# Linear attention of a fused tower: 128-row products replaced by products in 32x32 parts of TensorE, in a new order of the stages

## What was changed

Queries are made transposed (`qT`, and `qaT` scaled by g4 with g2 added, by ScalarE with values for each partition), so that no queries are spread and no VectorE transposes are made. Keys are not spread either: each step has 32 products of a 32x32 part of TensorE for the states, with keys taken directly from `kv` as weights and 256 columns of values, and 32 products of 32x32 with 128 columns for the queries. The masks and the product S1*S2 work on all four banks at once. `s12` is no longer masked by itself. Tiles 0 and 1 go through the attention (steps 0 to 3) before the keys and values of tiles 2 and 3 are made; the output layer, router and feed-forward of the first pair stand between, and partly within, steps 4 to 7. Buffers and PSUM banks are placed anew, zeroing of `kx` and `qx` is gone, some small operations move, and the transposes and products that only kept TensorE active before the spiral stage (`stay_warm(psA, 20)`, `stay_warm_tiled(2)`) are gone.

```diff
-            def spread_keys(t):                       # ScalarE
...
-                for r in range(4):
-                    last = nc.scalar.activation(kx[rr, t % 2, :, :, r, :], kk[rr], ACT.Copy)
+            def q_out(pr):
...
+                for hh in range(DH):
+                    ps = psB[:, 1, 2 * P * hh:2 * P * (hh + 1)]
+                    nc.scalar.activation(qT[:, hh, cols], ps, ACT.Identity, bias=vec('L0_attn_bq', hh)).then_inc(q_made, 1)
+                    nc.scalar.activation(qaT[:, hh, cols], ps, ACT.Identity, scale=g_col[:, 0, hh:hh + 1],
+                                         bias=g_col[:, 1, hh:hh + 1]).then_inc(q_made, 1)
-            def s1_step(n):
...
-                head_masked(s12[:, n % 2, :], psA[:, 0, :], mask_head64).then_inc(s1_masked, 1)
-            def mix_step(n):
-                act.wait_ge(smix_done, n + 1)
-                head_masked(smix[:, n % 2, :], psB[:, 0, :], mask_head).then_inc(smix_masked, 1)
+            def smix_step(n):
+                if n >= 2:
+                    act.wait_ge(y_done, n - 1)
+                act.wait_ge(s_done, n + 1)
+                d = s1mix[:, n % 2].rearrange("p r (b m e) -> p r b m e", b=8, m=2)
+                ps = step_banks(n)[:, :, 0:2 * P].rearrange("p r (b m e) -> p r b m e", b=8, m=2)
+                for m in range(2):
+                    last = nc.scalar.activation(d[:, :, :, m, :], ps[:, :, :, m, :], ACT.Copy, scale=mask_head[:, m:m + 1])
+                last.then_inc(smix_masked, 1)
...
-            def spread_queries(n):                    # VectorE
...
-                for dst, src in ((qx, q_tok), (qax, qa_tok)):
-                    for r in range(4):
-                        last = V.transpose(dst[rr, 4 * hh:4 * hh + 4, r, :], ...)
+            def s12_step(n):
+                dve.wait_ge(smix_masked, n + 1)
+                if n >= 2:
+                    dve.wait_ge(y_done, n - 1)
+                V.scalar_tensor_tensor(out=s12[:, n % 2], in0=s1mix[:, n % 2, :, 0:P], scalar=1.0 / (NB * NB), in1=step_banks(n)[:, :, 2 * P:3 * P],
+                                       op0=ALU.mult, op1=ALU.mult).then_inc(s12_made, 1)
...
+            s12_step(0)                               # VectorE's order
+            normalise(LN_ATTN, 1, h, u)
+            s12_step(1)
+            own_sequence(0)
+            s12_step(2)
+            own_sequence(1)
+            s12_step(3)
+            own_sequence(2)
+            own_sequence(3)
+            y_stats(0)
...
+            router_select(0)
+            s12_step(4)
+            ffn_residual(0)
+            s12_step(5)
+            own_sequence(4)
+            u_norm(0)
+            s12_step(6)
+            own_sequence(5)
+            l1_norm(0)
+            s12_step(7)
+            own_sequence(6)
+            own_sequence(7)
...
+            def s_step(n):                            # TensorE
...
+                else:
+                    pe.wait_ge(y_made, n - 1)
+                for w in range(2):
+                    for r in range(4):
+                        rr = slice(32 * r, 32 * r + 32)
+                        for g in range(4):
+                            f = slice(hh * P + 32 * g, hh * P + 32 * g + 32)
+                            last = M(step_banks(n)[32 * g:32 * g + 32, r, w * P:(w + 2) * P].rearrange("p (s b i) -> p s b i", s=2, b=4),
+                                     kv[rr, t, 2 * D * w:2 * D * w + D][:, f], vx[t % 2][rr, 2 * w:2 * w + 2, :, f],
+                                     start=(w == 0), stop=(w == 1), skip_group_check=True)
+                last.then_inc(s_done, 1)
...
+                for m, (q, s) in enumerate(((qT, smix), (qaT, s12))):      # in query_step
+                    for r in range(4):
+                        for g in range(4):
+                            gg = slice(32 * g, 32 * g + 32)
+                            last = M(step_banks(n)[32 * r:32 * r + 32, g, 3 * P:4 * P],
+                                     q[gg, hh, t * P + 32 * r:t * P + 32 * r + 32], s[gg, n % 2, r, :], start=(m == 0), stop=(m == 1))
...
+            queries(0)                                # TensorE's order
+            keys_values(0)
+            keys_values(1)
+            value_sums(0)
+            value_sums(1)
+            for n in range(STEPS // 2):
+                s_step(n)
+                if n >= 1:
+                    query_step(n - 1)
+            query_step(STEPS // 2 - 1)
...
+            attn_T(1)
...
+            queries(1)
+            after_ln_T(T_WO, 0, y, ln_out[0], LN_Y)
+            keys_values(2)
...
+            wo_linear(0)
+            value_sums(2)
+            keys_values(3)
+            after_ln_T(T_FFN, 0, h, h1_made, 1)
+            value_sums(3)
+            ffn_linear(0)
+            score_linear(0)
...
+            for n in range(STEPS // 2, STEPS):
                 s_step(n)
...
+                if n > STEPS // 2:
                     query_step(n - 1)
+            pe.wait_ge(y_made, STEPS - 1)
+            after_ln_T(T_SPIRAL, 0, y, un_made, 1)
             query_step(STEPS - 1)
-
-            stay_warm(psA[:, 0, :], 20)
-            after_ln_T(T_SPIRAL, 0, y, un_made, 1)
-            stay_warm_tiled(2)
             pe.wait_ge(diag_made, DH)
             spiral_filter(0)
```

More of the change, by code:

```diff
@@ L242, in kv_bank, with bank, sum_bank, T_bank @@
         def kv_bank(t, j):
-            return psA[:, 2 * ((t + 1) % 2) + j, :]
+            return (((psA, 2), (psA, 3)), ((psA, 0), (psA, 1)), ((psB, 0), (psA, 0)), ((psA, 1), (psA, 2)))[t][j]
+        def bank(which):
+            return which[0][:, which[1], :]
+        def sum_bank(t):
+            return bank(((psB, 0), (psB, 3), (psA, 3), (psA, 3))[t])
+        def T_bank(st, pr):
+            return bank({(T_WO, 0): (psB, 3), (T_FFN, 0): (psB, 3), (T_SPIRAL, 0): (psA, 0)}.get((st, pr), (psB, 2 + pr)))
+        def wo_bank(pr):
+            return bank(((psB, 1), (psA, 3))[pr])
+        def ffn_bank(pr):
+            return bank(((psB, 2), (psA, 3))[pr])
+        def step_banks(n):
+            return psB if (n % 2 == 0) == (n < STEPS // 2) else psA
         def wT_quad(n):
@@ L412, in _ @@
[L412 to L429, removed]
@@ L437, in _ @@
[L437 to L444, removed]
@@ L445, in _, with filter_powers, low, top @@
-            last.then_inc(last_rep, 1)
+            def filter_powers():
+                pool.wait_ge(decay_made, 1)
+                pool.wait_ge(mag_inverse, 1)
+                nc.gpsimd.memset(pw[:, 0, 0, :], 1.0)
+                nc.gpsimd.memset(pw[:, 1, 0, :], 0.0)
+                step(nc.gpsimd.tensor_tensor(out=mag[:, 4, :], in0=mag[:, 2, :], in1=mag[:, 5, :], op=ALU.mult))
+                nc.gpsimd.tensor_tensor(out=pw[:, 0, 1, :], in0=both('L1_attn_phazor_re'), in1=mag[:, 4, :], op=ALU.mult)
+                step(nc.gpsimd.tensor_tensor(out=pw[:, 1, 1, :], in0=both('L1_attn_phazor_im'), in1=mag[:, 4, :], op=ALU.mult))
+                for m in (1, 2, 4):
+                    def low(ri):
+                        return pw[:, ri, 1:m + 1, :]
+                    def top(ri):
+                        return pw[:, ri, m:m + 1, :].to_broadcast([P, m, DH])
+                    nc.gpsimd.tensor_tensor(out=pt[:, 0, 0:m, :], in0=low(0), in1=top(0), op=ALU.mult)
+                    nc.gpsimd.tensor_tensor(out=pt[:, 1, 0:m, :], in0=low(1), in1=top(1), op=ALU.mult)
+                    nc.gpsimd.tensor_tensor(out=pt[:, 2, 0:m, :], in0=low(0), in1=top(1), op=ALU.mult)
+                    step(nc.gpsimd.tensor_tensor(out=pt[:, 3, 0:m, :], in0=low(1), in1=top(0), op=ALU.mult))
+                    nc.gpsimd.tensor_tensor(out=pw[:, 0, m + 1:2 * m + 1, :], in0=pt[:, 0, 0:m, :], in1=pt[:, 1, 0:m, :], op=ALU.subtract)
+                    step(nc.gpsimd.tensor_tensor(out=pw[:, 1, m + 1:2 * m + 1, :], in0=pt[:, 2, 0:m, :], in1=pt[:, 3, 0:m, :], op=ALU.add))
+                def colb(name):
+                    return both(name).unsqueeze(1).to_broadcast([P, NB, DH])
+                nc.gpsimd.tensor_tensor(out=pt[:, 0, :, :], in0=pw[:, 0, 0:NB, :], in1=colb('L1_attn_phazor_init_re'), op=ALU.mult)
+                nc.gpsimd.tensor_tensor(out=pt[:, 1, :, :], in0=pw[:, 1, 0:NB, :], in1=colb('L1_attn_phazor_init_im'), op=ALU.mult)
+                nc.gpsimd.tensor_tensor(out=pt[:, 2, :, :], in0=pw[:, 0, 1:NB + 1, :], in1=colb('L1_attn_last_conv_re'), op=ALU.mult)
+                step(nc.gpsimd.tensor_tensor(out=pt[:, 3, :, :], in0=pw[:, 1, 1:NB + 1, :], in1=colb('L1_attn_last_conv_im'), op=ALU.mult))
+                nc.gpsimd.tensor_tensor(out=filt[:, :, :], in0=pt[:, 0, :, :], in1=pt[:, 1, :, :], op=ALU.subtract)
+                nc.gpsimd.tensor_tensor(out=lastf[:, :, :], in0=pt[:, 2, :, :], in1=pt[:, 3, :, :], op=ALU.subtract).then_inc(filt_made, 1)
@@ L447, in row2, with last_rows @@
+            def last_rows():
+                pool.wait_ge(small_T, 10)
+                pool.wait_ge(filt_made, 1)
+                for dh in range(DH):
```

(206 more changed lines are left out.)

250 lines of the change are left out of this document (72 added, 178 removed).

## The program it belongs to

```python
def attention(x, ...):                    # per sequence: n = 8 tokens, 16 heads of d = 16
    q, k1, k2, v1, v2 = (heads(x + x @ W.T + b) for W, b in ...)
    S1 = einsum('bhnd,bhne->bhde', k1, v1) / n
    S2 = einsum('bhnd,bhne->bhde', k2, v2) / n
    v1m, v2m = v1.mean(axis=2), v2.mean(axis=2)
    S12 = S1 * S2
    out = (q @ S1 * v2m) * g1 + S12.sum(axis=2) * g2 + (q @ S2 * v1m) * g3 + (q @ S12) * g4
    return layernorm(out) @ Wo.T + bo
h = h + attention(layernorm(h)); h = h + routed_ffn(layernorm(h)); h = h + spiral_mlp(layernorm(h)); h = h + last(layernorm(h))
```

## Where the time went without the edit

| what | value |
|---|---|
| time, median of 3 runs | 252.81 us (252.26 to 253.75) |
| the profiled execution's own time | 252.29 us |
| its span in the profile | 250.6 us |
| mean granted TensorE clock | 0.991 of full speed |
| PE busy | 230.5 us (92%), 1438 instructions |
| PEld busy | 200.7 us (80%) |
| DVE busy | 175.2 us (70%), 366 instructions |
| ACT busy | 118.0 us (47%) |
| POOL busy | 66.5 us (27%) |
| chain that ended last, by engine | PE 46%, DVE 31%, DMA 11%, ACT 6%, issue 5% |

### One profiled run, no edit

How to read it: one execution, slowest core, us unless ns; L and a number is a source line. 1 busy time by engine, 2 the same in 40 slices (tenths; PEclk the granted TensorE clock), 3 DMA queues, 4 the chain that set the end, 5 groups by cost and what they waited for, 6 DMA issues and landing times.

```text
span 250.6 us, 3792 instructions
## 1 busy us (share of the span) xinstructions
PE 230.5 (92%) x1438; PEld 200.7 (80%) x1438; DVE 175.2 (70%) x366; ACT 118.0 (47%) x217; POOL 66.5 (27%) x115
## 2 busy tenths in 40 slices
PE   6879999899999999589898998999999899998993
PEld 6779998788888888464457998989897678897882
DVE  1406975999999999979558778788888546233214
ACT  1433685283192592301960476760752287216411
POOL 5000070000000008830992397910003200322011
PEclk9979999999999999999999999999999999999999
DMA  7999999999709100000000000000000000000101
GB/s 254 278 249 337 228 215 312 226 242 214 217 9 308 30 0 0 1 3 0 0 0 0 3 1 0 3 0 3 1 3 0 1 3 0 0 3 0 42 0 42
DMA packets 8695, 20.20 MB, mean 81 GB/s; under 512 B 1239, under 2 KB 6630, under 8 KB 7143
## 3 DMA queue, kind: packets, MB, share of 16 engines
q1 hardware_dynamic: 8647, 19.96, 30.0%
q10 hardware_dynamic: 30, 0.02, 0.0%
HBM read 19.44 MB, written 0.52 MB: 80 GB/s over the span
## 4 chain that ended last, share of the span: by engine, by line
PE 46%; DVE 31%; DMA 11%; ACT 6%; issue 5%; SPq 0%; ACTq 0%; DVEq 0%
PE psA L1267 7%; DMA diag_space<-in_x 6%; DMA region_x<-in_x 5%; PE psB L1255 4%; PE psA L1500 4%; PE psA L1426 4%; DVE comb L976 4%; DVE kx L820 4%; PE psA L1378 3%; DVE region_raw L806 3%; DVE kx L806 3%; PE psB L1426 3%; PE psA L1604 3%; PE psA L1403 3%; PE psA L1517 3%
## 5 line engine op out<-in xcount | busy, mean ns | idle before, releaser
L1267 PE MATMUL psA<-region_wT,region_xT 128*128 128x256 f32 x256 | 60.5, 380 | 0.0
L1267 PEld LDWEIGHTS psA<-region_wT,region_xT 128*128 128x128 f32 x256 | 46.4, 191 | 5.1
L820 DVE TENSOR_TENSOR kx<-region_xT 128x1024 f32<-128x1024 f32 x16 | 19.0, 1219 | 12.7 <-ACT region_xT L536 12.7
L536 ACT ACTIVATE region_xT<-psB 128x512 f32<-128x512 f32 (+3 forms) x36 | 18.0, 545 | 20.2 <-PE psB L1255 20.2
L976 DVE STREAM_TRANSPOSE comb<-region_wT 32x128 f32<-32x128 f32 x64 | 19.3, 302 | 0.8
L407 POOL MEMSET kx<- 128x1024 f32 x4 | 3.6, 954 | 58.8 <-DVE comb L839 58.8
L549 ACT ACTIVATE region_raw<-region_raw 128x2048 f32<-128x2048 f32 x8 | 15.3, 1912 | 6.2 <-DVE region_raw L854 6.2
L854 DVE SCALAR_TENSOR_TENSOR region_raw<-blocksum,region_xT 128x2048 f32<-128x2048 f32 x8 | 18.0, 2286 | 0.2
L806 DVE TENSOR_TENSOR region_raw<-region_raw 128x2048 f32<-128x2048 f32 (+2 forms) x12 | 17.2, 1434 | 0.3
L1255 PE MATMUL psB<-ident,region_x 128*128 128x128 f32 x96 | 14.8, 297 | 2.7 <-DMA region_x<-in_x 2.7
L1255 PEld LDWEIGHTS psB<-ident,region_x 128*128 128x128 f32 x96 | 13.0, 155 | 4.4 <-DMA region_x<-in_x 2.9
(11 more groups left out here) (196 smaller groups left out, 467.9 us busy)
## 6 DMA issues: line engine op xcount, KB each, us to landing
region_x<-in_x SPq DMA_DIRECT2D x5, 1024.0 KB, 16.1
region_raw<-in_L_tok_conv_w SPq DMA_DIRECT2D x4, 1024.0 KB, 12.7
diag_space<-in_x SPq DMA_DIRECT2D x2, 1024.0 KB, 20.1
region_x<-in_L_attn_w SPq DMA_DIRECT2D x2, 1024.0 KB, 6.3
region_x<-in_x SPq DMA_DIRECT2D x1, 960.0 KB
proj_space<-in_L_tok_proj_w SPq DMA_DIRECT2D x1, 768.0 KB, 15.7
region_raw<-in_L_attn_Wk SPq DMA_DIRECT2D x2, 256.0 KB, 9.2
region_raw<-in_L_attn_Wv SPq DMA_DIRECT2D x2, 256.0 KB, 9.4
```

Of the source, the lines that this page charges most:

```text
L536: last = nc.scalar.activation(dst[:, g0:g1, :, 0:n1], src[:, g0:g1, :, 0:n1], ACT.Copy)
L820: made = tree(V.tensor_tensor(out=buf[:, 4 * half:4 * half + 4, :], in0=xT[:, i % 2, k:k + 4, :], in1=xT[:, i % 2, k + 4:k + 8, :], op=op))
L1267: last = M(psA[:, i % 2, 0:D], xT[:, i % 2, 2 * q + k, dh * P:(dh + 1) * P], wT[:, 2 * q + k, dh, :], start=(q == 0 and k == 0 and dh == 0 ...
```

## Measured

Run time went up by 1.4%.

The changed kernel took 256.19 us (median of 4 runs, 256.02 to 258.06) against 253.03 us for the kernel before (now 4 runs): ratio 1.0142, interval 1.0086 to 1.0198, so it is slower, by less than 2%. In the profiled execution the span is 254.5 us instead of 250.6, and the mean granted TensorE clock is 0.925 instead of 0.991. TensorE is busy for 211.4 us instead of 230.5, VectorE for 161.8 instead of 175.2: work was removed from both engines, and yet the kernel became slower.

The account below looks back on a forecast made before the run. It took a loop of about 4.9 us through TensorE, ScalarE and VectorE to bound the steps. The filter starts 6.5 us earlier: 252.8 less 6.5 is 246.3, plus 0.7 for missed waits, 247 us; range 241.5 to 254.

Parts of the forecast that it names:

- The removed work is off the path: Attention steps: most of TensorE's work and VectorE's transposes go, yet the steps gain only about 0.5 us each.
- a loop through three engines: Attention steps: states 1.2, two masks 1.45, S1*S2 0.69, previous step's four operations 1.5; about 4.9 us with semaphore delays.
- own sequence: VectorE, attention loop: the previous step's four operations of 0.35 us (1.5), after which the next states may start.
- The clock stays at full: TensorE in steps and filter: likeliest case without the halved clock, states 1.2 us and queries 1.1 us, 247 us in all.
- the strongest way to a slower kernel: TensorE's clock halves: products cost 1.1 us more per loop, filter and tile 2 keys up to twice; 256 us, slower 0.18.
- the sum: Attention loop: the addition giving about 4.9 us, with 1.2 us for the states with 256 columns.
- VectorE's operations keep the durations of the kernel before: VectorE in the new order: durations based on the kernel before, such as S1*S2 0.69 us and four operations of 0.35.
- Step 0 starts at 123 us, the filter at 184: Walk through the new order: steps 0 to 3 from 123 to 143 us, steps 4 to 7 up to 184.
- Behind the filter the work is unchanged: After the first spiral filter starts: unchanged work, so the earlier start comes off the 252.8 us total.
- The saving itself: Start of the spiral filter: 6.5 us earlier than the 190.67 us of the kernel before.

## Looking back

### Why the prediction was wrong

The forecast was 247 us (241.5 to 254), faster; measured were 256.19 us, slower by 1.4%. The main cause is TensorE's clock: in the new steps TensorE waits for ScalarE and VectorE in every loop, its granted clock falls to half for much of them (0.50 from 135 to 140 us), and all that it does there and in the spiral filter behind takes longer. With full 128x128 transposes put into those waits, and nothing else changed, the clock stayed near 1 (0.986 on average instead of 0.925) and the ratio to the kernel before went from 1.0142 to 0.9956 (over the faster half of its runs; all ten have a median of 254.79 us). Where GpSimd was held back already, the same transposes took the ratio from 1.0019 to 0.9871, in runs that lie close together. The second cause is VectorE beside GpSimd: with GpSimd's expansions held back until VectorE's layernorm and router products were done, the ratio went from 1.0142 to 1.0019. That is about 3 us, where the transposes alone gained about 4 us by the faster half of their runs and 1.4 by all ten; that the clock is the larger of the two is likely, but not beyond doubt. With both edits the kernel took 248.93 us, where the changed kernel in the same session took 257.02 and the kernel before 252.08. That is a gain of 1.3% over the kernel before, and 2 us from the forecast.

- *The removed work is off the path; a loop through three engines takes its place, about 4.9 us.* Right in kind. The chain runs states, masks, S1*S2, own sequence, states. At half clock it measured 6.02 us; at full clock the same parts sum to 5.1 us (6.02 less the 0.9 us that the states lose), against 5.36 us a step before. So nearly all of the 19 us of TensorE time and 13 us of VectorE time that the change takes off the two engines gave nothing. Turning VectorE's order, so that the next states don't wait for the masks, gained about 0.8 points (ratio 1.0061), its size not settled.
- *The clock stays at full; its fall was named only as the strongest way to a slower kernel, at 256 us.* This is the step that failed: the likeliest case was built on full-clock durations, although the forecast itself saw the waits and that the fillers were gone. A slower kernel was given a chance of 0.18. States took 2.38 us instead of 1.48 (the sum had 1.2, too little even at full clock), queries 1.74 instead of 1.06, the filter 6.08 instead of 4.78. That the named time of 256 us came out to 0.2 us is in part luck: it put up to twice the time on the filter and on the keys of tile 2, but the filter took 1.3 us more and those keys ran at full clock (1.00 from 150 us on), and GpSimd's part was not in it. The Trainium skill, "TensorE: Matmul & The Clock Gate", section "HAM oscillation — how this bites in real kernels", describes a loop of matrix products whose wait in every round, for a DMA of about 3 to 5 us, brings the clock down each time. This case's traces show the like with shorter waits: TensorE stands still for 2.3 to 2.4 us of a loop of 6.02 us, at a granted clock of 0.50.
- *VectorE's operations keep the durations of the kernel before.* This step failed too, for those that moved beside GpSimd's expansions: four layernorm operations took 4.0 us instead of 1.7, and normalising and weighting for the router 4.6 instead of about 1.6. That is 5.3 us on the path, in stretches where the old kernel had VectorE on other work. With GpSimd held back they were at 0.37 to 0.44 us each again. The Trainium skill, "SBUF — State Buffer", section "SBUF: two separate sides", says that GpSimd and some VectorE operations share a port pair that one of them holds for a whole instruction; the traces agree that these operations are slowed, up to threefold, while those that read PSUM beside GpSimd's expansions kept their 0.68 us.
- *Step 0 starts at 123 us, the filter at 184.* Measured 127.4 and 193.3. Of the 9.3 us, 4.4 arose before step 0, 3.2 between the halves (3.0 of it beside GpSimd), and 2.0 in steps 4 to 7, of which 1.5 came back with the full transposes in the waits (23.5 us from step 4 to the filter instead of 25.0). Of the 4.4 us, 2.35 are VectorE beside GpSimd; the rest seems to be mostly ScalarE, for which the second pair's layernorm stood from 111.4 us, with its statistics ready, to its square root at 116.3 (queries, then two table loads of 1.28 us). No run changed that, so its share is not shown. Steps 0 to 3 took the 20 us expected in spite of the clock, since the masks were shorter than estimated (1.27 instead of 1.45 us) and the first two steps overlapped.
- *Behind the filter the work is unchanged.* Right: the later start (2.6 us) and the slower filter (1.3 us) are the whole 3.9 us of the span. The saving itself was a little off in its own terms: 190.67 less 184 is 6.7 us and not 6.5.

### What to carry to other kernels

Taking work from the busiest engine pays only as far as the loop that takes its place is shorter; add that loop up, with all its engines, before counting on the saving. Where the busiest engine will wait in every round, price the stretch and what follows it at half clock too before choosing the likeliest case, and weigh a few large fillers in the waits (many small ones made it 9 us worse). When an operation of VectorE moves, see what GpSimd does at that time, and hold back GpSimd's work that has slack.

### What was not expected of the hardware

Transposes of float32 in full size held the clock: with them in the waits it was granted at 0.90 to 1.00 in the steps, but for one stretch of 5 us at 0.75, against 0.50 in steps 2 and 3 without them. Long runs of small matmul instructions showed stops of 1.1 to 1.9 us in which TensorE waited for nothing that the profile names: three between 134 and 144 us in the kernel with small products in the waits (6501 instructions), two of 1.3 and 1.8 us in the kernel with full transposes in the waits and GpSimd held back (5119), and none in the steps in the timeline of the changed kernel (4788). Of the stops of TensorE between 134 and 200 us that the timelines of these two and of the kernel with full transposes alone put down to nothing, 0.2 to 1.9 us long, each ended 1.2 to 1.6 us after a packet of 16 KB of the instruction queue (queue 8 of the page) had landed. For the stop that ends at 143.29 us the packet landed at 141.85, for the one that ends at 142.31 it landed at 140.89. That points to TensorE waiting for its own instructions; no edit tested it. The kernel with full transposes alone has two groups of times, 251.0 to 252.6 and 254.5 to 256.7 us; that such stops part them is a guess.
